# Cross attention stage of a fused decoder layer: an unrolled, software pipelined order over four pairs of batches, and keys times context as one 512-column block

## The chip, the cores and the metric

One NeuronCore of a Trainium2 chip runs the whole program. The metric is the device time of one execution in microseconds (us), median of three runs. A NeuronCore has five engines with queues of their own: TensorE (PE, matmuls into PSUM banks, with its weight loads shown as PEld), VectorE (DVE), ScalarE (ACT), GpSimd (POOL) and SyncE (SP), which here only issues DMAs. They meet at semaphores alone, and each works off its queue in order.

## The reference, cut to what matters

The layer is self attention, cross attention and a gated feed-forward network, each added to its input and normalised. The change touches the cross attention. It is linear attention over the feature axis: x has 32 batches of 64 rows by 512 columns, and the 64 rows are its channels.

```python
x = _layernorm(x + attn(x))
x = _layernorm(x + _L0_xattn_ref(x, ctx, ctx, ...))
x = _layernorm(x + ffn(x))

def _L0_xattn_ref(q, k, v, Wq, Wk, Wv, Wo, bo, g):
    qh = einsum('bcn,oc->bon', q, Wq).reshape(b, 8, 64, -1)
    kh = einsum('bcn,oc->bon', k, Wk).reshape(b, 8, 64, -1)
    vh = einsum('bcn,oc->bon', v, Wv).reshape(b, 8, 64, -1)
    qh = softmax(qh, axis=-2) * 64 ** -0.5
    kh = softmax(kh, axis=-1)
    context = einsum('bhdn,bhen->bhde', kh, vh)
    out = einsum('bhde,bhdn->bhen', context, qh).reshape(b, 512, -1)
    out = einsum('bcn,oc->bon', out, Wo) + bo[None, :, None]
    norm = maximum(sqrt(sum(out * out, axis=1, keepdims=True)), 1e-12)
    return out / norm * g * sqrt(64)
```

## The kernel before

The program has three stages, each a block with one instruction list per engine: `attention_phase` (unrolled), `cross_phase`, `feed_forward_phase` (a loop over eight tiles of 256 tokens). All start and end with every engine.

`cross_phase` works on pairs of batches, 16 pairs, one per iteration of a loop on every engine. The first iteration is written out, on most engines the last one too. Within a pair, the 512 hidden channels are four chunks of 128. For chunk j of the keys and each of the two batches b, `project_k` makes a bank of PSUM from the context (two matmuls with split operands, L1110), `max_k` on VectorE takes the row maximum (L922), `exp_k` on ScalarE writes `e` and the row sums (L829), `transpose_k` turns `e` by four transposes a batch (L1136), and `copy_k` moves the bank to `kT` (ScalarE L846, VectorE L968). `keys_ctx(i, j)` (L1154) multiplies the 128 columns of chunk j with the transposed context, both batches side by side in the two halves of 64 columns of the array; its result is G. Wv is applied afterwards: `mix` (L1166) multiplies G (copied as gT, L857) by the product of Wv and Wo, and `fold_sums` (L961) scales by the key sums into `m`.

For chunk n of the queries (chunks of tokens' features, 128 at a time), `project_q` (L1120) makes a bank a batch, `max_q` (L929) takes maxima over heads, the shift by the maximum is done on VectorE for n of 0 and 2 (L935) and by a matmul for 1 and 3 (`shift_q`, L1127). `exp_q` (L837, L841), `sum_q` and a reciprocal (L943, L946) follow, GpSimd divides (`divide`, L782), TensorE transposes, and `copy_q` (L852, L974) moves the bank to `q`. `output` (L1176) multiplies `m` and `q`, `copy_y` (L861) adds the bias, `squares` (L807) and `sum_squares` (L1183) give the norms. x and the context of the next pair are loaded by DMA, rounded on ScalarE (L881, L821) and their low part is made on GpSimd (L58).

The projections of keys and queries share four PSUM banks as two sets (`proj_bank`: set s % 2 of the chunk), the transposes have one bank a batch, and `kT` has two slots, so each keys block must come soon after its transposes. The order of the work is written by hand on every engine. On TensorE an iteration i runs the keys and most of the queries of pair i, and from pair i − 1 the last shift, the transposes of q1, q2 and q3, `mix`, `output` and `sum_squares`:

```python
project_k(i, 3); transpose_k(i, 0); output(i - 1)
project_q(i, 0); transpose_k(i, 1); keys_ctx(i, 0)
project_q(i, 1); transpose_k(i, 2); keys_ctx(i, 1)
project_q(i, 2); shift_q(i, 1); transpose_k(i, 3); keys_ctx(i, 2)
sum_squares(i - 1); project_q(i, 3); transpose_q(i, 0); keys_ctx(i, 3)
```

SyncE loads pair i + 1 once the buffers are free, in the order context, x, transposed context (`load_next`); the three feed-forward weights (1792 KB each) are issued after `load_next(0)`. After the last pair, `first_rows_*` normalise the first 256 tokens for the feed-forward stage; VectorE's L1051 is the first of that chain.

Of the kernel before, what the change touches and what calls it, by code (L numbers as in the profile page):

```python
# [643 lines left out]
def cross_phase(nc, ident, identb, x1, stats, cross, ctx_d, ctxT_d, out_y, sumsq, ffn_weights, ffn_w_in, g_d,  # L644
                g_scaled, xT_hi, xT_lo):

    w_same, w_cross, wvo, bo = cross.w_same, cross.w_cross, cross.wvo, cross.bo
    c_raw, c_split, c_in, c_rounded, c_ready = cross.c_raw, cross.c_split, cross.c_in, cross.c_rounded, cross.c_ready
    with ExitStack() as c:
# [10 lines left out]
        kT = sb("ekT", [P, 2, 2, DC, P])  # L669
# [6 lines left out]
        q_max = sb("q_max", [P, 2, XH], BF16)  # L676
        q_maxv = sb("q_maxv", [P, 2, XH])
# [12 lines left out]
        def proj_bank(s, b):  # L690
            return ps[:, 2 * (s % 2) + b, :]

        def t_bank(b):
# [20 lines left out]
        p_done, kmax_done, qmax_done, shift_done, exp_done = (sem(n) for n in (  # L714
            "p_done", "kmax_done", "qmax_done", "xshift_done", "xexp_done"))
        vshift_done = sem("vshift_done")
        sum_done, inv_done, q_ready = sem("sum_done"), sem("inv_done"), sem("q_ready")
        t_done, g_done, gT_ready = sem("xt_done"), sem("g_done"), sem("gT_ready")
        tcopy_done = [sem("tcopy_done0"), sem("tcopy_done1")]
        m_done, kinv_done, m_ready = sem("m_done"), sem("kinv_done"), sem("m_ready")  # L720
        waited, sp_waited = sem("waited"), sem("sp_waited")
        y_done, y_ready, sq_ready, sumsq_done, sumsq_ready = (sem(n) for n in (
            "xy_done", "xy_ready", "sq_ready", "sumsq_done", "sumsq_ready"))

        with nc.Block() as block:
            @block.sync
            def _(sp):
                def load_ctx(i):
                    for half in range(2):
                        sp.dma_start(c_raw[L * half:L * half + L, :, :],  # L730
                                     ctx_d[:, bass.ds(2 * i, 2), :]).then_inc(c_in, 16)

                def load_ctxT(i):
                    for b in range(2):
                        sp.dma_start(ctxT[:, :, b, :], ctxT_d[:, bass.ds((2 * i + b) * DC, DC), :]).then_inc(ctxT_in, 16)

                def load_x(i):
                    sp.wait_ge(x1_ready, i + 1)
                    sp.sem_inc(sp_waited, 1)
                    for b in range(2):  # L740
                        for half in range(2):
                            sp.dma_start(x_raw[L * half:L * half + L, b, :].unsqueeze(1),
                                         x1[L * b:L * b + L, bass.ds(i, 1), :]).then_inc(x_in, 16)

                def load_next(i):
                    sp.wait_ge(c_ready, i + 1)
                    sp.sem_inc(sp_waited, 1)
                    load_ctx(i + 1)
                    sp.wait_ge(x_ready, i + 1)
                    sp.sem_inc(sp_waited, 1)  # L750
                    load_x(i + 1)
                    sp.wait_ge(g_done, 4 * i + 4)
                    sp.sem_inc(sp_waited, 1)
                    load_ctxT(i + 1)
# [5 lines left out]
                load_next(0)  # L760

                for w, w_d in ffn_weights:
                    sp.dma_start(w[:, :, :], w_d).then_inc(ffn_w_in, 16)
                with sp.Fori(1, PAIRS - 1) as i:
                    load_next(i)

            @block.gpsimd
            def _(pool):
# [6 lines left out]
                def split_ctx(i):  # L775
# [3 lines left out]
                def divide(i, n, b):  # L779
                    pool.wait_ge(inv_done, 8 * i + 2 * n + b + 1)  # L780
                    es = e[:, n, b, :].rearrange("p (h d) -> p h d", d=HW)
                    pool.tensor_tensor(es, es, q_inv[:, n, b, :].unsqueeze(2).broadcast_to([P, XH, HW]), ALU.mult)\  # L782
                        .then_inc(q_ready, 1)

                def iteration(i, first, last):
                    if not first:
                        for b in range(2):
                            divide(i - 1, 3, b)
                        pool.wait_ge(q_ready, 8 * i)
# [3 lines left out]
                    if not first:  # L793
                        squares(i - 1)
                    if not last:
                        if not first:
                            pool.wait_ge(sq_ready, i)
                        split_ctx(i + 1)
                        pool.wait_ge(c_ready, i + 2)
                    for n in range(3):  # L800
                        for b in range(2):
                            divide(i, n, b)

                def squares(i):
                    pool.wait_ge(y_ready, i + 1)
                    ys = out_y[:, bass.ds(i, 1), :]
                    pool.tensor_tensor(square[:, :].unsqueeze(1), ys, ys, ALU.mult).then_inc(sq_ready, 1)  # L807

                iteration(0, True, False)
                with pool.Fori(1, PAIRS - 1) as i:  # L810
                    iteration(i, False, False)
                iteration(PAIRS - 1, False, True)
                for b in range(2):
                    divide(PAIRS - 1, 3, b)
                squares(PAIRS - 1)

            @block.scalar
            def _(act):
                def split_ctx(i):
                    act.wait_ge(c_in, 32 * i + 32)  # L820
# [809 lines left out]
```

## Time and profile before

| | us |
|---|---|
| median of 3 runs (lowest, highest) | 1087.68 (1086.31, 1087.78) |
| the profiled execution | 1087.67 |
| its span, first to last instruction | 1085.9 |
| busy: TensorE, VectorE, ScalarE, GpSimd | 1031.4, 672.1, 548.1, 425.5 |
| granted TensorE clock, mean | 0.980 |

Busy time of TensorE joins overlapping matmuls: one matmul's row is longer than its distance to the next, so work is compared by starts. "Idle before" is the time in which an engine did nothing before a row, with what released it. The granted clock is the share of full speed (2.4 GHz).

### The profile page before, as it was taken

How to read it: one execution, taken by the hardware profiler on the slowest of the kernel's cores; microseconds unless marked ns; L12 is line 12 of the kernel's file. 1: busy time of each engine (PE TensorE's matmuls, PEld its weight loads, DVE VectorE, ACT ScalarE, POOL GpSimd, SP SyncE). 2: the span in 40 equal slices, each digit the busy share in tenths (PEclk: the TensorE clock that was granted, in tenths of full speed). 3: DMA queues.
4: the chain of work that ended last, by engine and by line, in shares of the span. 5: the costliest groups of instructions: out<-in, count | busy, mean ns of one | idle time of the engine just before them, and what ended most of it. 6: DMA issues, size and time to landing. Idle time of an engine off the chain costs nothing. (4 is left out here: it accounts for less than half of the span.)

```text
span 1085.9 us, 24294 instructions
## 1 busy us (share of the span) xinstructions
PE 1031.4 (95%) x8928; PEld 798.2 (74%) x8928; DVE 672.1 (62%) x1341; ACT 548.1 (50%) x1147; POOL 425.5 (39%) x412
## 2 busy tenths in 40 slices
PE   5899999999978799999999999999799999999996
PEld 5788888888756577777777777776577777777774
DVE  3455455545637688888888888888534543544433
ACT  4333333333426577777777777775343433434332
POOL 4344334433343355555555555554222222222221
PEclk9999999999988899999999999999899999999999
DMA  7312202220112721122122222210000000000001
GB/s 230 81 21 59 59 4 58 59 59 2 41 30 69 252 49 48 48 48 48 48 48 56 52 60 55 48 29 1 1 1 20 0 19 19 17 2 19 19 2 39
DMA packets 47633, 49.47 MB, mean 46 GB/s; under 512 B 21728, under 2 KB 31712, under 8 KB 47584
## 3 DMA queue, kind: packets, MB, share of 16 engines
q1 hardware_dynamic: 47584, 48.78, 17.0%
q8 instruction: 35, 0.57, 0.2%
q14 instruction: 14, 0.11, 0.0%
HBM read 31.99 MB, written 4.19 MB: 33 GB/s over the span
## 5 line engine op out<-in xcount | busy, mean ns | idle before, releaser
L782 POOL TENSOR_TENSOR e<-e,q_inv 128x512 f32<-128x512 f32 x128 | 130.9, 1043 | 82.2 <-DVE q_inv L946 80.0
L1328 POOL TENSOR_TENSOR h_lo<-h,h_hi 128x256 f16<-128x256 f32 x112 | 74.9, 669 | 222.4 <-ACT h_hi L1361 221.6
L1449 DVE TENSOR_TENSOR h<-ps_c,gate 128x256 f32<-128x256 f32 x112 | 47.0, 420 | 160.5 <-ACT gate L1357 160.3
L227 POOL TENSOR_TENSOR prob<-prob,neg_max 128x512 f32<-128x512 f32 x64 | 65.4, 1042 | 193.3 <-DVE neg_max L400 193.3
L1357 ACT ACTIVATE gate<-ps_c 128x256 f32<-128x256 f32 x112 | 42.9, 383 | 190.6 <-PE ps_c L1522 190.5
L1136 PEld LDWEIGHTS ps_b<-ident,e 128*128 128x128 f32 x1024 | 120.5, 142 | 21.1 <-POOL e L782 1.7
L1136 PE MATMUL ps_b<-ident,e 128*128 128x128 f32 x1024 | 133.8, 274 | 1.3 <-POOL e L782 1.3
L1522 PE MATMUL ps_c<-x2T_hi,wg 128*128 128x256 f16 x448 | 104.6, 274 | 3.3 <-DVEq L1391 3.3
L1522 PE MATMUL ps_c<-x2T_lo,wg 128*128 128x256 f16 x448 | 104.6, 274 | 0.0
L1522 PE MATMUL ps_c<-x2T_hi,wu 128*128 128x256 f16 x448 | 104.6, 274 | 0.0
L1522 PE MATMUL ps_c<-x2T_lo,wu 128*128 128x256 f16 x448 | 104.6, 274 | 0.0
L465 PE MATMUL ps_a<-xT_hi,w_hi 128*128 128x256 f32 x256 | 76.9, 300 | 14.1 <-DVE w_lo L371 11.4
L943 DVE TENSOR_REDUCE q_sum<-e 128x8 f32<-128x512 f32 x128 | 85.9, 671 | 7.2 <-ACT e L837 7.2
L829 ACT ACTIVATE e<-ps_b,k_max 128x512 f32<-128x512 f32 x128 | 87.3, 701 | 3.4 <-DVE k_max L922 3.3
L1532 PE MATMUL ps_c<-wd,h_hi 128*128 128x512 f16 x224 | 85.0, 379 | 0.7 <-POOL h_lo L1328 0.7
L1532 PE MATMUL ps_c<-wd,h_lo 128*128 128x512 f16 x224 | 84.9, 379 | 0.0
L922 DVE TENSOR_REDUCE k_max<-ps_b 128x1 f32<-128x512 f32 x128 | 82.0, 680 | 3.6 <-PE ps_b L1110 3.6
L465 PE MATMUL ps_a<-xT_hi,w_lo 128*128 128x256 f32 x256 | 73.9, 289 | 0.0
L465 PE MATMUL ps_a<-xT_lo,w_hi 128*128 128x256 f32 x256 | 73.8, 288 | 0.0
L1154 PE MATMUL ps_b<-ekT,ctxT 128*64 128x128 f32 x1024 | 70.8, 281 | 0.0
L929 DVE TENSOR_REDUCE q_maxv<-ps_b 128x8 f32<-128x512 f32 x64 | 41.3, 685 | 46.9 <-PE ps_b L1120 45.5
L1120 PE MATMUL ps_b<-xw_same,x_split 128*128 128x512 f32 x128 | 58.1, 454 | 10.2 <-ACT e L837 6.2
(169 smaller groups left out, 2407.3 us busy)
## 6 DMA issues: line engine op xcount, KB each, us to landing
c_raw<-in_ctx SPq DMA_DIRECT2D x32, 256.0 KB, 4.0
x_raw<-y SPq DMA_DIRECT2D x64, 128.0 KB, 2.3
xT<-in_xT SPq DMA_DIRECT2D x8, 512.0 KB, 7.0
xb<-in_x SPq DMA_DIRECT2D x8, 512.0 KB, 4.5
k_diag<-kT SPq DMA_DIRECT2D x64, 64.0 KB, 2.9
ctxT<-in_ctxT SPq DMA_DIRECT2D x32, 128.0 KB, 2.4
out<-result SPq DMA_DIRECT2D x8, 512.0 KB, 2.8
wg<-in_wgT SPq DMA_DIRECT2D x1, 1792.0 KB, 9.1
```

The lines of the kernel that those rows point to most:

```text
L227: pool.tensor_tensor(scores, scores, neg_max[:, s % 4, :].unsqueeze(2).broadcast_to([P, HC, L]), ALU.add).then_inc(shift_done, 1)
L465: ins = pe.matmul(out, a, b, start=(c == 0 and k == 0), stop=(c == n - 1 and k == 2))
L782: pool.tensor_tensor(es, es, q_inv[:, n, b, :].unsqueeze(2).broadcast_to([P, XH, HW]), ALU.mult)\
L829: act.activation(e[:, j, b, :], proj_bank(j, b), ACT.Exp, bias=k_max[:, j, b, :], accum_out=k_sum[:, b, j:j + 1]).then_inc(exp_done, 1)
L922: dve.tensor_reduce(k_max[:, j, b, :], proj_bank(j, b), AX.X, ALU.max, negate=True)\
L943: dve.tensor_reduce(q_sum[:, n, b, :], e[:, n, b, :].rearrange("p (h d) -> p h d", d=HW), AX.X, ALU.add).then_inc(sum_done, 1)
L1120: ins = pe.matmul(proj_bank(n, b), x_split[:, b, P * n:P * n + P], w[:, :], start=(r == 0), stop=(r == 1))
L1136: ins = pe.transpose(t_bank(b)[:, P * r:P * r + P], e[:, slot, b, P * r:P * r + P], ident[:, :])
L1154: ins = pe.matmul(G[HW * b:HW * b + HW, P * j:P * j + P], ctxT[:, n, b, :], kT[:, j % 2, b, n, :], start=(n == 0), stop=(n == DC - 1))
L1328: pool.tensor_tensor(h_lo[:, f, :], h[:, f % 2, :], h_hi[:, f, :], ALU.subtract).then_inc(h_ready, 1)
L1522: ins = pe.matmul(GU(f)[:, TOK * k:TOK * k + TOK], w[:, cc, fs], part[:, cc, :], start=(cc == 0 and r == 0), stop=(cc == DC - 1 and r == 1))
L1532: ins = pe.matmul(down(tt), part[:, f, P * tt:P * tt + P], wd[:, f, :], start=(f == 0 and r == 0), stop=(f == FC - 1 and r == 1))
```

## The change

The cross stage has no loops any more: all 16 pairs are written out on every engine, 19 steps (`steps = range(PAIRS + 3)`). In a step four pairs are at work: `new` (its context is rounded and its x normalised), `mid` (keys, queries 0 to 2), `old` (third transpose of keys, query 3, all query transposes, keys times context, `mix`) and `done` (output, norms). `kT` has one slot that holds all four chunks, and `keys_ctx` is one block a pair with 512 moving columns. Semaphores that counted keys and queries together are split, so each wait is on a count of its own (`count(i, n, b)`); waits for buffers that the old order implied are now written. Reciprocals of the query sums are made for two batches at once. `copy_g` goes from ScalarE to VectorE. The weights of the feed-forward stage are issued right after the context of pair 1 and ahead of x of pair 1. ScalarE waits for g before its first step.

```diff
-        kT = sb("ekT", [P, 2, 2, DC, P])
+        kT = sb("ekT", [P, 2, DC, D])
-        def proj_bank(s, b):
-            return ps[:, 2 * (s % 2) + b, :]
+        k_set, q_set = (1, 0, 1, 0), (0, 1, 1, 0)
...
                 load_ctxT(0)
                 load_x(0)
                 for half in range(2):
                     sp.dma_start(g_raw[L * half:L * half + L, :], g_d).then_inc(g_in, 16)
-                load_next(0)
+                load_ctx(1)
                 for w, w_d in ffn_weights:
                     sp.dma_start(w[:, :, :], w_d).then_inc(ffn_w_in, 16)
-                with sp.Fori(1, PAIRS - 1) as i:
-                    load_next(i)
+                for i in range(1, PAIRS):
+                    load_x(i)
+                    if i < last:
+                        load_ctx(i + 1)
+                    load_ctxT(i)
...
+                def invert_q(i, n):
+                    dve.wait_ge(sum_done, count(i, n, 1))
+                    if i > 0:
+                        dve.wait_ge(q_ready, count(i - 1, n, 1))
+                    dve.reciprocal(q_inv[:, n, :, :], q_sum[:, n, :, :]).then_inc(inv_done, 1)
...
-                def keys_ctx(i, j):
-                    for b in range(2):
-                        pe.wait_ge(tcopy_done[b], 8 * i + j + 2)
-                    if j == 0:
-                        pe.wait_ge(ctxT_in, 32 * i + 32)
+                def keys_ctx(i):
+                    for b in range(2):
+                        pe.wait_ge(tcopy_done[b], k_turn[i])
+                    pe.wait_ge(ctxT_in, 32 * i + 32)
+                    if i > 0:
+                        pe.wait_ge(m_ready, 2 * i - 1)
                     for n in range(DC):
                         for b in range(2):
-                            ins = pe.matmul(G[HW * b:HW * b + HW, P * j:P * j + P], ctxT[:, n, b, :], kT[:, j % 2, b, n, :],
+                            ins = pe.matmul(G[HW * b:HW * b + HW, :], ctxT[:, n, b, :], kT[:, b, n, :],
                                             start=(n == 0), stop=(n == DC - 1))
```

TensorE's order in a step (each line under `if live(...)` of its pair, left out here), and those of ScalarE, VectorE and GpSimd:

```python
output(done); transpose_k(old, 3); project_q(old, 3); transpose_q(old, 0)
project_k(mid, 0); shift_q(old, 3); transpose_q(old, 1); keys_ctx(old); transpose_q(old, 2)
project_k(mid, 1); project_k(mid, 2); transpose_k(mid, 0); mix(old)
project_q(mid, 0); transpose_q(old, 3); project_q(mid, 1); sum_squares(done)
transpose_k(mid, 1); project_k(mid, 3); shift_q(mid, 1); transpose_k(mid, 2); project_q(mid, 2)
...
act: copy_k(old, 2, 0); exp_k(old, 3); copy_y(done); copy_k(old, 3, 0 and 1); copy_q(old, 0, 0)
     exp_q(old, 2); exp_q(old, 3); copy_q(old, 1, 0 and 1); round_x(mid); exp_k(mid, 0)
     copy_q(old, 2, 0 and 1); exp_k(mid, 1); copy_k(mid, 0, 1); exp_k(mid, 2); copy_q(old, 3, 0 and 1)
     exp_q(mid, 0); copy_k(mid, 1, 0 and 1); exp_q(mid, 1); round_c(new)
dve: max_q(old, 2); shift_q(old, 2); max_q(old, 3); copy_q(old, 0, 1); normalise(new); sum_q(old, 2)
     invert_k(old); invert_q(old, 2); max_k(mid, 0); sum_q(old, 3); invert_q(old, 3); copy_g(old)
     max_k(mid, 1); max_k(mid, 2); copy_k(mid, 0, 0); fold(old); max_q(mid, 0); shift_q(mid, 0)
     max_q(mid, 1); copy_sumsq(done); sum_q(mid, 0); max_k(mid, 3); invert_q(mid, 0); sum_q(mid, 1)
     invert_q(mid, 1); copy_k(mid, 2, 1)
pool: low_c(mid); divide(old, 1); squares(done); divide(old, 2); low_x(mid); divide(old, 3); divide(mid, 0)
```

How this moves TensorE's instructions around keys times context: in the loop before, a block of 128 columns stands between transposes (`ident`, `e`) and the next projection of queries.

```order
L1154 MATMUL ps_b<-ekT,ctxT 64x128 x8
L1118 REGISTER_ALU
L1120 MATMUL ps_b<-xw_same,x_split 128x512
L1120 MATMUL ps_b<-xw_cross,x_split 128x512
L1118 REGISTER_ALU
L1120 MATMUL ps_b<-xw_same,x_split 128x512
L1120 MATMUL ps_b<-xw_cross,x_split 128x512
L1134 REGISTER_ALU
L1136 MATMUL ps_b<-ident,e 128x128 x8
L1154 MATMUL ps_b<-ekT,ctxT 64x128 x8
```

After, the one block of 512 columns stands between transposes of queries (L1215), and the transposes behind it have a projection of keys (L1176) right behind them.

```order
L1195 MATMUL ps_b<-q_max,identb 128x512 x2
L1215 MATMUL ps_b<-ident,e 128x128 x8
L1229 MATMUL ps_b<-ekT,ctxT 64x512 x8
L1215 MATMUL ps_b<-ident,e 128x128 x8
L1176 MATMUL ps_b<-c_split,xw_same 128x512
L1176 MATMUL ps_b<-c_split,xw_cross 128x512
```

What moved: four short blocks went, one long one came, and transposes stand next to projections.

At the start of the stage on ScalarE, before the change the exponentials of the keys (L829) came first and x was rounded (L881) after four of them; g was read only after the first pair.

```order
L824 ACTIVATE ln_root<-ln_var 128x16 [waits ln_var_ready]
L829 ACT_TABLE_LOAD [waits kmax_done]
L829 ACTIVATE e,k_sum<-ps_b,k_max 128x512 [waits xsmall_in]
L829 ACTIVATE e,k_sum<-ps_b,k_max 128x512 [waits kmax_done] x3
L881 ACTIVATE x_split<-x_raw 128x1024 [waits x_in]
```

After:

```order
L825 ACTIVATE ln_root<-ln_var 128x16 [waits ln_var_ready]
L893 ACTIVATE g_scaled<-g_raw 128x1 [waits g_in,xsmall_in]
L836 ACTIVATE x_split<-x_raw 128x1024 [waits x_in]
L845 ACT_TABLE_LOAD
L845 ACTIVATE e,k_sum<-ps_b,k_max 128x512 [waits kmax_done] x4
```

What moved: g and then x stand ahead of the first exponential.

## Rows read from the trace of the kernel before

**Rows 1.** The page: busy time, share of the span, instructions of each engine.

```profile
PE 1031.4 (95%) x8928; PEld 798.2 (74%) x8928; DVE 672.1 (62%) x1341; ACT 548.1 (50%) x1147; POOL 425.5 (39%) x412
```

**Rows 2.** Windows, one iteration: length, busy of each engine, PEclk, DMA share, GB/s.

```profile
428.00:454.00 26.00, 26.00 (x226) 19.23 (x221) 22.38 (x46) 19.00 (x41) 13.95 (x11) 1.00 0.21 50
```

**Rows 3.** Timeline of TensorE, ends of the loop: start, duration, line, tiles, count.

```profile
386.61 0.50 PE L1110 MATMUL ps_b<-c_split,xw_same 128*128 128x512 f32 x1
...
750.78 0.60 PE L1127 MATMUL ps_b<-q_max,identb 128*128 128x512 bf16 x2
...
769.93 0.37 PE L1522 MATMUL ps_c<-x2T_hi,wg 128*128 128x256 f16 x1 [3.31 <-DVEq L1391]
```

**Rows 4.** Timeline of TensorE, the unrolled iteration 0.

```profile
326.23 0.79 PE L1110 MATMUL ps_b<-c_split,xw_same 128*128 128x512 f32 x1 [2.19 <-POOL half_ones L772]
...
337.97 0.80 PE L1120 MATMUL ps_b<-xw_same,x_split 128*128 128x512 f32 x1 [3.98 <-POOL x_split L58]
...
345.46 1.09 PE L1154 MATMUL ps_b<-ekT,ctxT 128*64 128x128 f32 x16
346.48 0.50 PE L1120 MATMUL ps_b<-xw_same,x_split 128*128 128x512 f32 x1
```

**Rows 5.** Timeline of ScalarE, first two iterations.

```profile
328.25 1.28 ACT L829 ACT_TABLE_LOAD   x1 [0.73 <-DVE k_max L922]
...
334.37 1.06 ACT L881 ACTIVATE x_split<-x_raw 128x1024 fp32r<-128x1024 f32 x1 [2.03 <-DMA x_raw<-y]
...
376.20 1.06 ACT L821 ACTIVATE c_split<-c_raw 128x1024 fp32r<-128x1024 f32 x1 [7.92 <-DMA c_raw<-in_ctx]
```

**Rows 6.** Timeline of SyncE's DMA issues, same stretch.

```profile
332.61 1.24 SPq L759 DMA_DIRECT2D g_raw<-in_g  x2
...
354.12 0.51 SPq L763 DMA_DIRECT2D wg<-in_wgT  x1
...
356.17 10.98 SPq L730 DMA_DIRECT2D c_raw<-in_ctx  x2
```

**Rows 7.** Timeline of TensorE, one iteration of the loop.

```profile
436.62 1.04 PE L1136 MATMUL ps_b<-ident,e 128*128 128x128 f32 x8
437.59 1.09 PE L1154 MATMUL ps_b<-ekT,ctxT 128*64 128x128 f32 x16
438.61 0.50 PE L1110 MATMUL ps_b<-c_split,xw_same 128*128 128x512 f32 x1
...
439.66 0.60 PE L1127 MATMUL ps_b<-q_max,identb 128*128 128x512 bf16 x2
440.10 1.04 PE L1136 MATMUL ps_b<-ident,e 128*128 128x128 f32 x8
440.89 0.48 PE L1110 MATMUL ps_b<-c_split,xw_same 128*128 128x512 f32 x1
...
441.44 0.39 PE L1110 MATMUL ps_b<-c_split,xw_same 128*128 128x512 f32 x1
...
441.90 1.03 PE L1136 MATMUL ps_b<-ident,e 128*128 128x128 f32 x8
...
447.57 3.65 PE L1176 MATMUL ps_b<-qs,m 128*64 128x512 f32 x16
451.15 0.50 PE L1120 MATMUL ps_b<-xw_same,x_split 128*128 128x512 f32 x1
```

**Rows 8.** Instruction fetches by DMA in 30:320 and in 378:760: packets, MB, share.

```profile
q8 instruction: 23, 0.38, 0.5%
...
q8 instruction: 2, 0.03, 0.0%
```

**Rows 9.** Timeline of ScalarE, one iteration of the loop.

```profile
440.08 1.09 ACT L841 ACTIVATE e<-ps_b 128x512 f32<-128x512 f32 x2 [1.74 <-PE ps_b L1127]
...
451.37 0.69 ACT L861 ACTIVATE cross_y<-ps_b,xbo 128x512 f32 x1 [1.02 <-PE ps_b L1176]
```

**Rows 10.** Timeline of VectorE, start of the chain behind the last pair.

```profile
758.05 0.68 DVE L1051 TENSOR_TENSOR c_raw<-ps_b,cross_y 128x512 f32<-128x512 f32 x1
```

More of the change, by code:

```diff
@@ L792, in iteration, with divide @@
                     pool.wait_ge(x_ready, i + 1)
[L793 to L802, printed above, removed]
+                def divide(i, n):
+                    pool.wait_ge(inv_done, 4 * i + n + 1)
+                    for b in range(2):
+                        es = e[:, n, b, :].rearrange("p (h d) -> p h d", d=HW)
+                        pool.tensor_tensor(es, es, q_inv[:, n, b, :].unsqueeze(2).broadcast_to([P, XH, HW]), ALU.mult)\
+                            .then_inc(q_ready, 1)
+                    pool.wait_ge(q_ready, count(i, n, 1))
@@ L815, in _ @@
-                squares(PAIRS - 1)
+                    if i > 0:
+                        pool.wait_ge(sumsq_done, i)
+                    pool.tensor_tensor(square[:, :], out_y[:, i, :], out_y[:, i, :], ALU.mult).then_inc(sq_ready, 1)
+                    pool.wait_ge(sq_ready, i + 1)
+                for step in steps:
+                    new, mid, old, done = step, step - 1, step - 2, step - 3
+                    if live(mid) and mid > 0:
+                        low_c(mid)
+                    if live(old):
+                        divide(old, 1)
+                    if live(done):
+                        squares(done)
+                    if live(old):
+                        divide(old, 2)
+                    if live(mid):
+                        low_x(mid)
+                    if live(old):
+                        divide(old, 3)
+                    if live(mid):
+                        divide(mid, 0)
@@ L1124, in shift_q @@
+                    users[q_set[n]] = ("q", i, n)
                 def shift_q(i, n):
-                    for b in (range(2) if n in tensor_shifts else ()):
-                        pe.wait_ge(qmax_done, 8 * i + 2 * n + b + 1)
-                        pe.matmul(proj_bank(n, b).rearrange("p (h d) -> p h d", d=HW), identb[:, :],
-                                  q_max[:, b, :].unsqueeze(2).broadcast_to([P, XH, HW]), start=False, stop=True,
+                    for b in range(2):
+                        pe.wait_ge(qmax_done, count(i, n, b))
+                        pe.matmul(q_bank(n, b).rearrange("p (h d) -> p h d", d=HW), identb[:, :],
+                                  q_max[:, n, b, :].unsqueeze(2).broadcast_to([P, XH, HW]), start=False, stop=True,
@@ L1237, in _ @@
                     ins.then_inc(r_spread, 1)
-                output(PAIRS - 1)
+                pe.wait_ge(ones_step, 3)
+                pe.wait_ge(cross.w_split, 4)
+                for step in steps:
+                    new, mid, old, done = step, step - 1, step - 2, step - 3
+                    if live(done) and done < last:
+                        output(done)
+                    if live(old):
+                        transpose_k(old, 3)
+                        k_turn[old] = turns[0]
+                        project_q(old, 3)
+                        transpose_q(old, 0)
+                    if live(mid):
+                        project_k(mid, 0)
+                    if live(old):
+                        shift_q(old, 3)
+                        transpose_q(old, 1)
+                        keys_ctx(old)
+                        transpose_q(old, 2)
+                    if live(mid):
+                        project_k(mid, 1)
+                        project_k(mid, 2)
+                        transpose_k(mid, 0)
+                    if live(old):
+                        mix(old)
+                    if live(mid):
+                        project_q(mid, 0)
+                    if live(old):
+                        transpose_q(old, 3)
+                        q_turn[old] = turns[0]
+                    if live(mid):
+                        project_q(mid, 1)
+                    if live(done) and done < last:
+                        sum_squares(done)
+                    if live(mid):
+                        transpose_k(mid, 1)
+                        project_k(mid, 3)
+                        shift_q(mid, 1)
+                        transpose_k(mid, 2)
+                        project_q(mid, 2)
+                for p in range(2):
+                    spread_first_norms(p)
+                output(last)
                 for p in range(2):
```

489 lines of the change are left out of this document (250 added, 239 removed).

## The prediction

> **What bounds the kernel now.** I read the page's busy shares first, then the windows, then the timeline of TensorE through one iteration of the cross loop, then the other engines around its waits. The page gives TensorE 95% of the span [rows 1]. In the window of one iteration TensorE is busy for all 26.00 us at a granted clock of 1.00 (the 2.4 GHz level), while VectorE has 22.38, ScalarE 19.00 and GpSimd 13.95 us [rows 2]. So in the loop no other engine is waited for, and what counts is how far apart TensorE starts its groups. From the first projection of iteration 2 (386.61) to the end of iteration 15 (750.78) are 364.17 us for 14 iterations, 26.01 us each [rows 3]. The two first iterations, 326.23 to 386.61, take 60.38 us: TensorE waits 3.98 us for x_split of pair 0 [rows 4], and iteration 1 is held up by ScalarE, which sat 7.92 us before it could round c_raw [rows 5] and had exponentials queued behind; that load had been issued behind the three feed-forward weights, and its issue alone took 10.98 us [rows 6]. From 750.78 to the first gate matmul at 769.93 [rows 3] is a drain of 19.15 us.
>
> **The change in the steady state.** A step issues the same groups as an iteration, except that four blocks keys times context of 16 records (8 matmuls, two records each) become one. I price by start to start distances, since durations overlap.
> (a) Keys. A block of 128 columns takes 1.02 us (437.59 to 438.61) [rows 7], four take 4.10 with their rounding. The new block has the shape of the output product (two halves of 64 columns of the array, 512 moving columns, 16 records), which takes 3.58 (447.57 to 451.15) [rows 7]: −0.52 a pair. Bounds: 3.58 above, and below 4 x 1.02 if loading weights still set the pace, that is −0.52 to 0. I take −0.52, the row of identical shape.
> (b) Neighbours. Transposes that a projection follows take 0.79 (440.10 to 440.89) and that projection 1.01 (to 441.90), together 1.80. Apart they take 0.97 (436.62 to 437.59) and 1.05 (438.61 to 439.66), some 2.01 [rows 7]. Before, two of the eight transposes of a pair stand ahead of a projection; after, six do (those of k3 ahead of q3, q0 of k0, q2 of k1, q3 of q1, k1 of k3, k2 of q2). 4 x 0.21 = −0.84. Bounds: 0 if the closeness is special to that place, −0.84 if it is general; I take −0.84, since two places show it.
> (c) k1 and k2 stand together; the second half of a projection, two matmuls, takes 0.46 (441.44 to 441.90) [rows 7], so the second projection takes about 0.94 for 1.03: −0.09.
> The step is then 26.01 − 1.45 = 24.56 us.
> The registers and branches of the loop count for nothing: in iteration 0, which is unrolled, a keys block takes 345.46 to 346.48 = 1.02 us [rows 4], the same as in the loop and as at its turn [rows 7]. The Trainium skill (Runtime: NRT & Kernel Launch, "Instruction fetch mechanics") says that a taken branch outside the fetched window costs a fetch stall. Taken at its largest, the whole 1.02 us gap at each of 14 turns, that rule would make unrolling worth 14.3 us more, 1047 us in all; the trace disagrees: two 16 KB blocks were fetched in 378 to 760 [rows 8] and the turn is no longer than any other place.
>
> **Does a wait take the place of that?** With TensorE at 24.56 us a step (0 = output of the oldest pair), I walked the other queues. VectorE keeps its four bank copies (copy_g for one of them) and has four reciprocals fewer, so it needs about 21.6 us; ScalarE loses one copy, about 18.5. Tightest places:
> - The exponentials after shift_q(1). The shift starts, the transposes follow, and the projection q2 wants the bank 1.23 us after the shift. Exactly this stands before: shift 439.66, projection 440.89, second half 441.44 [rows 7], exponentials 440.08 to 441.17 [rows 9], no idle. Slack 0.2 us.
> - The step's start. copy_y starts 3.80 us after the output product starts (451.37 against 447.57) [rows 7, 9], so ScalarE copies k3 from about 4.4 to 5.5; the next transposes want the banks at 5.38 and 5.86. The first half is copied by 4.98, the second by 5.46. Slack 0.4 us.
> - The divisions of q2 on GpSimd end near 11.3, their transposes start at 12.16. Slack 0.8 us.
> All else has over 0.5 us, so I count nothing.
>
> **Start and drain.** ScalarE now waits for g_raw before anything. It was issued at 332.61 [rows 6], and the layer norm's terms no longer stand behind two maxima, so x and g come some 1.4 us earlier; still ScalarE starts at about 334.2, rounds x until 335.3 (before it began at 334.37) and only then loads the exponential's table (1.28 us, at 328.25 before) and computes the first exponentials [rows 5]. So k2 waits until 337.3 where before it was long done; q0 starts at 340.9 (before 337.97 [rows 4]). TensorE idles for 7 us and restarts at the 1.2 GHz level, as the row at 337.97 shows with 0.80 us a matmul against 0.50 [rows 4, 7]. From there the chain maximum, exponential, copy carries step 1 to 348.1. In step 2 tk3 waits 1.4 us for its exponentials; k0 waits for low_c(1), which stands on GpSimd behind the division of q0, until 353.1, and tq1 for a division until 355.1. After that TensorE runs through. The weights are now issued near 334 instead of 354.12, and x of pair 1 behind them. Before, what stood behind them was usable 22.1 us after (354.12 to 376.20) [rows 5, 6], so x lands near 356, just as ScalarE asks for it (356.8). Step 3 starts at 371.1. The start is 44.9 us for 60.4: −15.5. Cover: if x comes 2 us late these are 2 us lost.
> 14 full steps of 24.56: 343.8 for 364.2, −20.4.
> Drain: at 714.9 step 17 begins. Nothing of a newer pair fills it: output 3.58, the four transposes, q3, shift, keys 3.58, mix, sums of squares and small waits reach the first spread bank at 16.2 us. The chain from there is unchanged, 758.05 [rows 10] to 769.93 [rows 3], 11.9 us. 28.1 against 19.15: +8.95.
> Sum: −15.5 − 20.4 + 9.0 = −26.9 us. The profiled execution took 1087.67 us for a span of 1085.9, and its time is the median's 1087.68, so 1060.8; I say **1061**.
>
> **Rivals.**
> 1. *Waits in the walk that are closer than I reckon.* 14 steps each 0.5 us longer, at copy_y or the exponentials of q1, give 1068. For: slacks of 0.2 and 0.4 us. Against: both patterns exist before without idle.
> 2. *Only the keys block pays.* If the loop was bound by TensorE anyway and neighbours give nothing, the steps give 0.52 x 14 = 7.3 instead of 20.4: 1074. This is also the case that the pipelining doesn't do what its name says. Against: the 0.79 + 1.01 places [rows 7].
> 3. *Slower: code fetch.* The cross stage's code runs once instead of being looped. A step has about 350 matmul and weight records, some 1.4 blocks. The attention stage, unrolled, fetched 23 blocks in 290 us [rows 8]. If a fetch stalled TensorE, 17 steps would pay; from 26.9 / 17 = 1.6 us a step, 1.1 us a block, the gain is gone, and at twice that the time is 1115. Against: in the unrolled iteration 0 the groups keep their 1.02 us [rows 4].
> 4. *Better:* start waits are smaller than walked (the division and low_c order), 1055.
>
> **How the numbers follow.** Forecast 0.55 (1057 to 1064), rival 1 0.18, rival 2 0.13, rival 4 0.08, rival 3 0.06, of which 0.04 end slower. The range 1053 to 1073 holds the forecast, rivals 1 and 4 and about half of rival 2; left out is some 0.13. A measurement of this kernel can tell 0.2%, 2.2 us, from no change. Faster 0.94, same 0.02, slower 0.04.
>
> **What would show it.** Right: in the window of one step TensorE busy throughout, starts of the output product 24.56 us apart, the keys block 3.58 long, transposes before a projection 0.79; output(0) near 371, the first gate matmul near 743. Wrong: idle before TensorE's groups that recurs each step and names ScalarE or VectorE (rival 1), step length 25.5 with no idle (rival 2), idle with "issue" and gaps at fixed numbers of instructions (rival 3), ScalarE waiting for the DMA of x_raw of pair 1 for over 2 us.

## The result and the profile after

The changed kernel takes 1064.03 us (median of four runs, 1063.73 to 1064.61) where the kernel before takes 1086.99 beside it: a ratio of 0.977, interval 0.976 to 0.979, 2.3% faster. The prediction was 1061, range 1053 to 1073. The span of its profiled execution is 1061.9 us, 24.0 less than the 1085.9 before.

The page, busy time of each engine (against [rows 1]), then the window of one step (against [rows 2]):

```profile
PE 1009.1 (95%) x8160; PEld 755.7 (71%) x8160; DVE 659.2 (62%) x1274; ACT 552.8 (52%) x1150; POOL 425.5 (40%) x412
```

```profile
421.00:445.77 24.77, 24.77 (x174) 16.70 (x172) 21.66 (x43) 19.23 (x41) 14.10 (x13) 1.00 0.23 54
```

TensorE is busy for the whole of a step, at a granted clock of 1.00, as it was busy for the whole of an iteration. So no wait took the place of another in the steady state, and the gain there is a shorter sequence on TensorE. The timeline of TensorE through one step (start, duration, line, tiles, count), against [rows 7]:

```profile
470.11 3.65 PE L1251 MATMUL ps_b<-qs,m 128*64 128x512 f32 x16
473.70 1.09 PE L1205 MATMUL ps_b<-ident,e 128*128 128x128 f32 x8
474.55 0.48 PE L1187 MATMUL ps_b<-xw_same,x_split 128*128 128x512 f32 x1
...
475.57 1.03 PE L1215 MATMUL ps_b<-ident,e 128*128 128x128 f32 x8
476.36 0.47 PE L1176 MATMUL ps_b<-c_split,xw_same 128*128 128x512 f32 x1
...
477.36 0.61 PE L1195 MATMUL ps_b<-q_max,identb 128*128 128x512 bf16 x2
477.81 1.04 PE L1215 MATMUL ps_b<-ident,e 128*128 128x128 f32 x8
478.77 3.65 PE L1229 MATMUL ps_b<-ekT,ctxT 128*64 128x512 f32 x16
482.36 1.09 PE L1215 MATMUL ps_b<-ident,e 128*128 128x128 f32 x8
483.21 0.48 PE L1176 MATMUL ps_b<-c_split,xw_same 128*128 128x512 f32 x1
...
493.77 0.48 PE L1187 MATMUL ps_b<-xw_same,x_split 128*128 128x512 f32 x1
...
494.88 3.65 PE L1251 MATMUL ps_b<-qs,m 128*64 128x512 f32 x16
```

From output product to output product a step is 24.77 us (the 14 full steps sum to 346.75), where the iteration was 26.01. Summing start to start distances by kind of group over one iteration of the timeline before and one step after shows where the 1.24 us went:

| groups in a pair | before, us | after, us | difference |
|---|---|---|---|
| keys times context (4 blocks, now 1) | 4.10 | 3.59 | −0.51 |
| transposes (8) | 7.37 | 6.83 | −0.54 |
| projections (8) | 8.25 | 8.16 | −0.09 |
| sums of squares | 0.91 | 0.81 | −0.10 |
| output, mix, two shifts | 5.38 | 5.38 | 0.00 |

The start of the stage on TensorE, against [rows 4]:

```profile
337.21 0.79 PE L1176 MATMUL ps_b<-c_split,xw_same 128*128 128x512 f32 x1 [7.29 <-ACT e L845]
...
340.64 0.78 PE L1187 MATMUL ps_b<-xw_same,x_split 128*128 128x512 f32 x1
...
349.39 0.66 PE L1205 MATMUL ps_b<-ident,e 128*128 128x128 f32 x4 [1.31 <-ACT e L845]
...
353.06 0.50 PE L1176 MATMUL ps_b<-c_split,xw_same 128*128 128x512 f32 x1 [0.16 <-POOL c_split L58]
...
355.78 3.65 PE L1229 MATMUL ps_b<-ekT,ctxT 128*64 128x512 f32 x16
```

k2 waits 7.29 us for the first exponentials, which ScalarE makes only after g and x. The first output product starts at 371.03; before, the first was at 361.94, but the second only 33.60 us later. That 33.60 was the wait of c_raw behind the weights; now x of pair 1 stands behind them. On SyncE and ScalarE, against [rows 5, 6]:

```profile
333.51 0.60 SPq L766 DMA_DIRECT2D wg<-in_wgT  x1
...
337.63 9.64 SPq L757 DMA_DIRECT2D x_raw<-y  x4
```

```profile
356.44 1.08 ACT L836 ACTIVATE x_split<-x_raw 128x1024 fp32r<-128x1024 f32 x1
```

The issue of x_raw takes 9.64 us, yet ScalarE rounds it without idle before. The drain, from the last full step's output product to the first gate matmul:

```profile
717.78 3.65 PE L1251 MATMUL ps_b<-qs,m 128*64 128x512 f32 x16
...
740.76 1.11 PE L1316 MATMUL ps_b<-ident,c_raw 128*128 128x128 f32 x8 [2.56 <-DVE c_raw L1077]
741.71 0.95 PE L1259 MATMUL ps_b<-half_ones,square 128*128 128x2 f32 x8
745.96 0.37 PE L1596 MATMUL ps_c<-x2T_hi,wg 128*128 128x256 f16 x1 [3.31 <-DVEq L1465]
```

It takes 28.18 us, for 19.15 behind the last shift before [rows 3]. Behind the gate matmul both kernels take 316.0 us.

### The profile page after: what moved, and what is told of

It reads as the page before. It is cut to its first block and busy times, and to the rows that moved or that the text cites. A ratio compares the mean times of both kernels' runs of the same rounds, so it can differ in the third digit from the quotient of the medians.

```text
span 1061.9 us, 21774 instructions
## 1 busy us (share of the span) xinstructions
PE 1009.1 (95%) x8160; PEld 755.7 (71%) x8160; DVE 659.2 (62%) x1274; ACT 552.8 (52%) x1150; POOL 425.5 (40%) x412
## 3 DMA queue, kind: packets, MB, share of 16 engines
q1 hardware_dynamic: 47584, 48.78, 17.4%
## 5 line engine op out<-in xcount | busy, mean ns | idle before, releaser
L869 ACT ACTIVATE qs<-ps_b 128x512 f32<-128x512 f32 x112 | 61.8, 600 | 36.2 <-PE ps_b L1215 36.2
L964 DVE TENSOR_REDUCE q_sum<-e 128x8 f32<-128x512 f32 x128 | 80.4, 670 | 0.0
L1205 PEld LDWEIGHTS ps_b<-ident,e 128*128 128x128 f32 x512 | 59.4, 145 | 20.1 <-issue 12.4
L1215 PEld LDWEIGHTS ps_b<-ident,e 128*128 128x128 f32 x512 | 58.5, 141 | 20.9 <-issue 10.7
L1205 PE MATMUL ps_b<-ident,e 128*128 128x128 f32 x512 | 68.8, 278 | 1.7 <-ACT e L845 1.3
L1215 PE MATMUL ps_b<-ident,e 128*128 128x128 f32 x512 | 67.6, 274 | 0.1
```

The lines of the kernel that those rows point to most:

```text
L869: act.activation(q[:, b, :, P * n:P * n + P], t_bank(b).rearrange("p (j n) -> p j n", n=P), ACT.Copy).then_inc(tcopy_done[b], 1)
L964: dve.tensor_reduce(q_sum[:, n, b, :], e[:, n, b, :].rearrange("p (h d) -> p h d", d=HW), AX.X, ALU.add).then_inc(sum_done, 1)
L1205: ins = pe.transpose(t_bank(b)[:, P * r:P * r + P], e[:, j, b, P * r:P * r + P], ident[:, :])
L1215: ins = pe.transpose(t_bank(b)[:, P * r:P * r + P], e[:, n, b, P * r:P * r + P], ident[:, :])
```

## The experiments

The stage begins up to a few us earlier or later from execution to execution, since the attention stage ahead of it varies. So beside the ratio to the kernel before each run is read by two distances within the stage on TensorE: from its first projection of keys to the first gate matmul ("stage": 443.70 before, 419.72 after), and from output product to output product ("step"). Its two ends vary too where the instructions are the same, with the moment at which TensorE's granted clock falls (last section): up to the first output product the changed kernel takes 44.79 us and a_mix 44.15, and from the last full step's output product to the gate matmul 28.18 and 29.29, though its edit is worth only 0.04 us in the first and nothing in the second. So a difference of 1 to 2 us in "stage" alone says little, while the steps repeat to 0.02 us.

| run | ratio, interval | stage, us | step, us |
|---|---|---|---|
| b_unroll | 1.000 (0.999 to 1.001) | 443.78 | 26.01 |
| b_join | 0.998 (0.997 to 1.000) | 440.88 | 25.84 |
| b_weights | 0.992 (0.990 to 0.994) | 434.95 | 26.01 |
| b_keys1 | 0.995 (0.993 to 0.998) | 440.33 | 25.64 |
| b_keys1w | 0.986 (0.983 to 0.989) | 429.35 | 25.62 |
| a_keys4 | 0.979 (0.976 to 0.981) | 421.24 | 24.83 |
| a_mix | 0.976 (0.975 to 0.978) | 419.62 | 24.73 |
| a_start | 0.976 (0.973 to 0.978) | 417.00 | 24.77 |
| a_wlate | 0.978 (0.976 to 0.981) | 420.38 | 24.77 |
| a_best | 0.975 (0.973 to 0.976) | 416.23 | 24.77 |
| a_slack1 | 0.980 (0.978 to 0.982) | 423.58 | 24.93 |
| a_slack2 | 0.985 (0.983 to 0.987) | 429.63 | 25.47 |

**The loop alone.** In the kernel before, only the loops became Python loops, the order stayed.

```diff
-                with pe.Fori(1, PAIRS) as i:
+                for i in range(1, PAIRS):
```

> The kernel before with its five loops of the cross stage written out, in the old order. Theory (TensorE's groups are packed, the loop costs nothing): same as before within 0.2%, 1087 us, iterations 26.01 us apart. Rival (a taken branch costs a fetch stall, so that unrolling gives part of the gain): up to 1.02 us an iteration less, down to 1073 us. Rival (straight code must be fetched and stalls): longer, with idle before TensorE's groups at fixed counts of instructions.

Nothing changed: 26.01 us a step, stage 443.78 for 443.70. In 378 to 760 it fetched 27 blocks of instructions where the loop had fetched two [rows 8]. Neither the turn of the loop nor the fetching of unrolled code costs anything that can be seen, so rival 3 falls. The Trainium skill (Runtime: NRT & Kernel Launch, "Instruction fetch mechanics") says that a taken branch outside the fetched window stalls; no such stall shows here. The prediction put up to 14.3 us on it, and the stage is 0.08 us longer, not shorter.

**Neighbours alone.** In the kernel before, each keys block went ahead of the transposes of the next chunk instead of behind them, so that the transposes of k1 and k2 stand ahead of a projection and those of k3 ahead of the sums of squares. Only the first of the three moves is shown.

```diff
-                    transpose_k(i, 1)
                     keys_ctx(i, 0)
+                    transpose_k(i, 1)
```

> The kernel before; on TensorE alone the keys blocks 0, 1 and 2 change places with the transposes next to them, so that the transposes of k1 and k2 have a projection right behind them. No work and no other engine's order changes. Theory (transposes followed by a projection save 0.21 us): 0.42 us less a pair, iterations 25.6 us apart, 1081 us. Rival (the gain of the change is the overlap of four pairs, neighbours do nothing): 1087 us, or more if the copies of the transposes now come late for a keys block.

A step lost 0.17, not 0.42. Its timeline of TensorE:

```profile
450.97 0.50 PE L1120 MATMUL ps_b<-xw_same,x_split 128*128 128x512 f32 x1
...
452.10 1.09 PE L1154 MATMUL ps_b<-ekT,ctxT 128*64 128x128 f32 x16
453.12 1.09 PE L1136 MATMUL ps_b<-ident,e 128*128 128x128 f32 x8
453.97 0.48 PE L1120 MATMUL ps_b<-xw_same,x_split 128*128 128x512 f32 x1
...
455.09 1.09 PE L1154 MATMUL ps_b<-ekT,ctxT 128*64 128x128 f32 x16
```

The projection ahead of a keys block takes 1.13 instead of 1.02, the transposes behind one 0.85 instead of 0.79. So it isn't the projection behind transposes alone that makes them short. What costs is each edge of a narrow group, one whose stationary operand has 64 columns (keys, mix, output; 128*64 or 64*64 in the rows): transposes ahead of one take 0.97, 0.18 more than 0.79; a projection ahead of one 1.12, 0.10 more; transposes behind one 0.06 more. Narrow groups aren't the only ones with such a price: transposes behind a keys block take 0.93 ahead of the sums of squares (128*128, two moving columns) for 0.85 ahead of a projection.

**One keys block alone,** in the old loop and order, at the place of the fourth; and the same with the weights issued early.

```diff
-        kT = sb("ekT", [P, 2, 2, DC, P])
+        kT = sb("ekT", [P, 2, DC, D])
...
-                    keys_ctx(i, 0)
...
-                    keys_ctx(i, 3)
+                    keys_ctx(i)
```

> The kernel before, looped and in its old order on every engine, with the one 512-column keys block a pair at the place of the fourth block (kT with room for four chunks). What a narrow block costs behind transposes goes three times, and transposes then have projections behind them. Theory A (the gain in the steady state is TensorE's row of groups alone, the new order of the other engines earns nothing): iterations near 25.0 us apart without idle, 1072 us. Theory B (without the short blocks between them, transposes and projections of the old order come too close for ScalarE's copies and VectorE's maxima; the pipelining over four pairs is what keeps TensorE fed): idle of 0.5 to 1 us an iteration appears before TensorE's groups and names ScalarE, VectorE or GpSimd, iterations 25.5 to 26 us apart, 1079 to 1087 us.

25.64 us a step: 0.37 of the 1.24, with idle that names ScalarE, as Theory B has it. The three short blocks that went had covered something, as the timeline of TensorE shows:

```profile
504.33 1.04 PE L1136 MATMUL ps_b<-ident,e 128*128 128x128 f32 x8
505.75 0.50 PE L1120 MATMUL ps_b<-xw_same,x_split 128*128 128x512 f32 x1 [0.38 <-ACT e L837]
```

These transposes and the wait behind them take 1.42 us from start to start where 0.79 would do: the projection of q2 now stands 2 us closer behind that of q0 and waits for ScalarE's exponentials (L837) to free the bank. With the smaller delays behind it (1.09 for 1.01 on that projection, 1.01 for 0.97 on the transposes ahead of the keys block) waits take 0.75 us a step. Without them, by this estimate, the old order would be at 24.9, close to the changed kernel's 24.77: in the steady state the new order is worth mainly these waits. The transposes ahead of the sums of squares take 0.87 here, which is the edge named above and not a wait.

**The weights alone.** In the kernel before, the three weights were issued behind the context of pair 1 instead of behind all its loads.

```diff
                     load_ctx(i + 1)
+                    if isinstance(i, int) and i == 0:
+                        for w, w_d in ffn_weights:
+                            sp.dma_start(w[:, :, :], w_d).then_inc(ffn_w_in, 16)
...
                 load_next(0)
-
-                for w, w_d in ffn_weights:
-                    sp.dma_start(w[:, :, :], w_d).then_inc(ffn_w_in, 16)
```

> The kernel before with the three feed-forward weights issued right after the context of pair 1, ahead of x of pair 1. Theory (some 7 us of the gain at the start are the wait of ScalarE for c_raw of pair 2 behind the weights): that wait of 7.9 us and TensorE's idle of 6.2 us in iteration 1 go, and with them the restart at the lower clock, 1080 us. Rival (the weights collide with x of pair 1 in their place): a wait for x_raw of several us in iteration 1, 1084 to 1087 us.

> The same with the feed-forward weights issued right after the context of pair 1. Theory A: the gains of both edits add, 1063 us, as fast as the whole change. Theory B: some 9 us under b_keys1, 1070 to 1078 us.

The 33.60 between the first two output products became 26.01, and the stage lost 8.75 us, with nothing of the pipelining. With the keys block it lost 14.35; its median is 1074.31 us, as Theory B has it. So some 14 of the 24 us come without the new order; it adds 9.6: 14 steps of 0.85 make 12.0, and the two ends together, 72.97 for 70.60 us, give 2.4 back.

**Width against number of groups.** In the changed kernel, the keys block as four blocks of 128 columns one behind the other.

```diff
+                    for j in range(DC):
                         for n in range(DC):
                             for b in range(2):
-                                ... G[HW * b:HW * b + HW, :], ctxT[:, n, b, :], kT[:, b, n, :]
+                                ... G[HW * b:HW * b + HW, P * j:P * j + P], ctxT[:, n, b, :], kT[:, b, n, P * j:P * j + P]
```

> The changed kernel, its keys block cut into four of 128 moving columns at the same place, 64 records for 16. Theory (the weight load of 64 columns sets 64 ns a record at 128 columns): the block takes 4.10 for 3.58 us, 0.52 us a pair, 1072 us. Rival (the width is worth nothing, the array is busy as long): 3.6 us and 1064 us.

```profile
504.44 3.71 PE L1230 MATMUL ps_b<-ekT,ctxT 128*64 128x128 f32 x64
508.09 1.09 PE L1215 MATMUL ps_b<-ident,e 128*128 128x128 f32 x8
```

The rival holds: 64 records of 128 columns take 3.65 us (504.44 to 508.09), 16 records of 512 take 3.59. The width of the block is worth 0.06 us; that four blocks took 4.10 before is the cost of entering each of them anew. Loading the weights does not set the pace of this group.

**Moving one edge.** In the changed kernel, mix ahead of the transposes of k0.

```diff
                         project_k(mid, 2)
-                        transpose_k(mid, 0)
                     if live(old):
                         mix(old)
+                    if live(mid):
+                        transpose_k(mid, 0)
```

> In the changed kernel mix of the old pair goes ahead of the transposes of k0 instead of behind them: k1, k2, mix, transposes, q0. Theory A (each group with 64 stationary columns costs at its two edges: about 0.10 us on the projection ahead of it, 0.06 on the transposes behind it, and 0.17 on transposes ahead of it): k2 0.93 becomes 1.03, mix stays 0.90, the transposes 0.97 become 0.85, q0 1.04 becomes 1.02, so a step 24.73 us. Theory B (the prediction's rule: transposes that a projection follows take 0.79 and the projection 1.01): 0.97 becomes 0.79 and 1.04 becomes 1.01, a step 24.56 us. If copies come late instead, the step is longer than 24.77 with idle that names ScalarE or VectorE. The time is 1063 to 1064 by A, 1061 by B.

A step takes 24.73 us, Theory A to the hundredth; the prediction's rule would have 24.56. The timeline of TensorE:

```profile
508.82 0.40 PE L1176 MATMUL ps_b<-c_split,xw_same 128*128 128x512 f32 x1
...
509.84 0.97 PE L1240 MATMUL ps_b<-wvo,gT 64*64 64x64 f32 x32
510.75 1.09 PE L1205 MATMUL ps_b<-ident,e 128*128 128x128 f32 x8
511.60 0.48 PE L1187 MATMUL ps_b<-xw_same,x_split 128*128 128x512 f32 x1
```

k2 starts behind k1's 508.82 and takes 1.02 ahead of mix; the transposes behind mix take 0.85 and not 0.79, although a projection follows them.

**The slack at the step's start.** One, then two needless copies of 128 by 512 on ScalarE per full step, behind copy_y and ahead of the copies of k3.

```diff
                         copy_y(done)
+                        if 0 < done < last:
+                            for t in range(1):
+                                act.activation(junk[t][:, :], wvo[:, :, :].rearrange("p h c -> p (h c)"), ACT.Copy)
```

> One needless ScalarE copy of 128 by 512 per step (some 0.6 us busy, about 0.57 from start to start), set right behind copy_y and so ahead of the two copies of k3, in the 14 full steps. The prediction reckoned 0.4 us of slack there. Theory A (that slack is right): each step is 0.15 to 0.2 longer, 24.95 us, 2 to 3 us in all, 1066.5 us, with a short idle that names ScalarE before the transposes of q0. Theory B (more than 0.57 us of slack): 24.77 us a step and 1064.

> Two such copies per step, some 1.15 us. Theory A: each step 0.7 to 0.75 longer, 25.5 us, 10 us in all, 1074.5 us. Theory B: less than 0.5 us longer a step, under 1071 us. With the run of one copy this gives the slack as a number: 1.15 less the lengthening of a step.

The timeline of ScalarE with one, then with two copies:

```profile
478.74 0.69 ACT L881 ACTIVATE cross_y<-ps_b,xbo 128x512 f32<-128x512 f32 x1 [1.78 <-PE ps_b L1255]
479.33 0.62 ACT L904 ACTIVATE junk<-wvo 128x512 f32<-128x512 f32 x1
479.85 0.59 ACT L863 ACTIVATE ekT<-ps_b 128x512 f32<-128x512 f32 x1
```

```profile
476.60 1.14 ACT L904 ACTIVATE junk<-wvo 128x512 f32<-128x512 f32 x2
477.64 1.07 ACT L863 ACTIVATE ekT<-ps_b 128x512 f32<-128x512 f32 x2
```

A delay of 0.52 us lengthens a step by 0.16, one of 1.04 us by 0.70: the slack is 0.36 and 0.34 us, for 0.4 in the prediction, Theory A both times. In the second TensorE idles 0.44 us ahead of the transposes of q0. The profile mostly names GpSimd there, but the division that it ends then is that of q1; that of q0 had been done for 4.7 us, and what the transposes wait for is ScalarE's copy of k3 (477.64) out of their bank.

**The start.** Two edits of the changed kernel and both together: ScalarE computes the exponentials of k0 and k1 of pair 0 ahead of x, and reads g a step later (a_start); the weights go behind the loads of pair 2 (a_wlate).

```diff
-                act.wait_ge(g_in, 32)
-                act.activation(g_scaled[:, :], g_raw[:, :], ACT.Copy, scale=float(L) ** 0.5).then_inc(g_ready, 1)
...
+                    if mid == 0:
+                        exp_k(0, 0)
+                        exp_k(0, 1)
+                    if old == 0:
+                        act.wait_ge(g_in, 32)
```

```diff
                 load_ctx(1)
-                for w, w_d in ffn_weights:
-                    sp.dma_start(w[:, :, :], w_d).then_inc(ffn_w_in, 16)
...
                     load_ctxT(i)
+                    if i == 2:
+                        for w, w_d in ffn_weights:
+                            sp.dma_start(w[:, :, :], w_d).then_inc(ffn_w_in, 16)
```

> The changed kernel with ScalarE's start repaired: the exponentials of the first two key chunks of pair 0 come before x is rounded, and g is read one step later. Theory (the start lost time to the exponentials that stood behind g, x and the table load; TensorE sat 7.3 us): k2 starts near 331 instead of 337.2, q0 is then bound by x near 337.5 instead of 340.6, so output(0) starts some 3 us earlier, near 368, and the whole takes 1061 us. Rival (the start is bound by x through GpSimd and by the divisions of step 2 anyway): the same 1064 us.

> The changed kernel with the feed-forward weights issued only after the loads of pair 2, where no step waits for what stands behind them for most of 25 us. Theory (in the change x of pair 1 lands just as ScalarE asks for it, so the weights cost nothing where they are): output(0) near 371 and 1064 us. Rival (x of pair 1 behind the weights still costs the start 1 us or more): 1062 us or less.

> Both start edits together: ScalarE computes the exponentials of k0 and k1 of pair 0 before it rounds x and reads g a step later (alone it gave 2.7 us at output(0) and then waited 3.19 us for x of pair 1), and the feed-forward weights are issued behind the loads of pair 2, so that x of pair 1 no longer stands behind them. Theory A (the two waits stand one behind the other on the same chain): output(0) near 365.5, 24.77 us a step, 1058 to 1060 us, ratio to the kernel before 0.973 to 0.975. Theory B (GpSimd's x_split and low_c, not x, set the end of step 2 by then): output(0) stays at 368.4 and the time at 1062.

From the first projection to the first output product the changed kernel takes 44.79 us; a_start takes 41.97, a_wlate 43.81, a_best 41.23. So the exponentials' place is worth some 2.8 us of the 7.29 us wait. a_wlate's gain of 0.98 can't be put down to the weights: a_mix has them where the changed kernel has them and is still 0.64 faster there. What both have is the clock. Their first projection of q0 runs at full speed, where the changed kernel's, shown above at 340.64 with 0.78 us, runs at the lower level. First a_mix, then a_wlate:

```profile
341.34 0.53 PE L1187 MATMUL ps_b<-xw_same,x_split 128*128 128x512 f32 x1
```

```profile
339.19 0.48 PE L1188 MATMUL ps_b<-xw_same,x_split 128*128 128x512 f32 x1
```

VectorE's second maximum of q0 then starts 0.68 us (a_mix) and 0.96 us (a_wlate) sooner after the first projection, long before x of pair 1 is asked for, and nothing later adds to it. In the changed kernel ScalarE rounded x of pair 1 without idle, and a_wlate's median is 1064.51 for 1064.03: so the weights cost nothing measurable where they are, as the theory has it. a_start, which asks for x earlier, then shows this on ScalarE:

```profile
356.38 1.06 ACT L836 ACTIVATE x_split<-x_raw 128x1024 fp32r<-128x1024 f32 x1 [3.19 <-DMA x_raw<-y]
```

Taking this wait away in a_best gives 0.7 us, not 3.2. On TensorE it came through ScalarE's queue: the exponentials of k0, which free the banks of k2, stood behind the rounding. k1 and k2 take 2.60 us from start to start in a_start (first three rows) and 1.94 in a_best (last two), and the transposes behind them 1.04 for 0.97; these 0.73 us are the whole of the 0.7. The idle column shows only 0.17 of them, since a matmul's row is longer than its distance to the next.

```profile
356.81 0.48 PE L1183 MATMUL ps_b<-c_split,xw_same 128*128 128x512 f32 x1
...
358.16 0.50 PE L1183 MATMUL ps_b<-c_split,xw_same 128*128 128x512 f32 x1 [0.17 <-ACT e L845]
...
359.41 1.11 PE L1212 MATMUL ps_b<-ident,e 128*128 128x128 f32 x8
```

```profile
357.59 0.48 PE L1184 MATMUL ps_b<-c_split,xw_same 128*128 128x512 f32 x1
...
359.53 1.04 PE L1213 MATMUL ps_b<-ident,e 128*128 128x128 f32 x8
```

GpSimd was in time even with the wait: it had completed x_split by 359.96, and q0 of pair 1, its first reader, starts at 361.36. So Theory A, by which the start would shrink by some 3 us more, is wrong in size, and the time of 1061.66 is what Theory B gave. No run moved GpSimd's low parts and divisions, which Theory B names. By its stage a_best is 3.5 us shorter than the changed kernel, with the same drain of 28.18; the intervals of the two ratios (0.973 to 0.976 and 0.976 to 0.979) just meet. a_wlate lost 1.56 us in the drain, where the clock was lower (last section).

## Why the prediction was right, and where it was off

**The sum:** start −15.6 (−15.5 predicted), 14 steps −17.4 (−20.4), drain +9.0 (+9.0), together −24.0 for −26.9. The miss lies in the step alone.

**Bound in the steady state:** right. TensorE has no idle in a step. The slack at the step's start, 0.4 us in the walk, measured 0.35; that of the exponentials after the shift, 0.2, was not measured, but nothing waits there. Rival 1 has no share. ScalarE's work a step was reckoned at 18.5 us and is 19.23, without harm.

**(a) Keys, −0.52:** the number is right (−0.51), its reason isn't. It was given as the difference of shapes, with a bound of 0 "if loading weights still set the pace". Blocks of 128 columns standing together cost only 0.06 us more than one of 512 (a_keys4); the rest is the edges of three groups that are no longer there.

**(b) Neighbours, −0.84, and (c), −0.09:** this is the step that failed, by size. Measured are −0.54 on transposes, −0.09 on projections and −0.10 on the sums of squares, which the prediction had not priced: −0.73 for −0.93. The two places that gave 0.79, the one in [rows 7] and this one, have no group of 64 columns on either side:

```profile
444.80 1.04 PE L1136 MATMUL ps_b<-ident,e 128*128 128x128 f32 x8
445.59 0.48 PE L1110 MATMUL ps_b<-c_split,xw_same 128*128 128x512 f32 x1
```

Four of the eight after have an output, keys or mix beside them (0.85, 0.97, 0.85, 0.96), and the last projection stands ahead of the output product (1.11 for 1.01). The rule "a projection follows" fell in b_join and a_mix. What holds is the price of an edge, times their number: six such groups before, three after. The 0.21 us that the step was mis-sized make 2.9 us in 14 steps, which is nearly the whole distance from 1061 to 1064.

**Loop costs nothing:** right (b_unroll). Two instruction fetches in 378 to 760 before [rows 8] became these in 378 to 746 after, and the steps don't feel them:

```profile
q8 instruction: 21, 0.34, 0.4%
```

**Rival 2, only the keys block pays:** half of it is real, in another kernel. In the old order the block gives 0.37 and not 0.52, since q2 then waits for ScalarE. The prediction's table of slacks was made for the new order alone and didn't ask what the old one would have done.

**Start, −15.5:** right at nearly every place that was named. k2 at 337.3 (337.21), q0 at 340.9 (340.64), tk3's wait 1.4 (1.31), k0 at 353.1 (353.06), step 3 at 371.1 (371.03). x of pair 1 came without idle, as reckoned from the 22.1 us. b_weights shows that 8.75 us of it are the place of the weights and none of the pipelining.

**Drain, 28.1:** right, 28.18 us.

That both ends agree to 0.1 us is in part luck: with nearly the same instructions, a_mix's start was 0.64 us shorter and its drain 1.1 us longer, with nothing but the moments at which the clock rose and fell to tell them apart.

## What to carry to other kernels

Price a TensorE sequence by start to start distances for each pair of neighbouring groups, and look at which group stands on both sides before a distance is called typical; a narrow group between transposes paid at each of its edges, and merging such groups paid more than widening them. Before merging blocks, ask what the removed ones covered: here a bank wait on ScalarE of 0.6 us stood right behind them, and the new order was worth what it hides. And test the small edit alone first: one move of three weight loads gave over a third of the gain of a rewrite of all queues.

## What the runs showed of the hardware

Edges: with fp32 operands, transposes of 8 records take 0.79 us ahead of a projection or a shift and 0.97 ahead of a group with 64 stationary columns, and 0.85 behind one. Ahead of the sums of squares, which aren't narrow, they take 0.93 behind a keys block. Why isn't settled; no run tells the width of the stationary operand from the kind of matmul around it.

The clock in the drain: before the last transposes TensorE idles 2.56 us in the changed kernel and in a_wlate. In the changed kernel they then take 1.11 us, in a_wlate, with the same work ahead of them, 1.97, and the window 738 to 742 shows granted clocks of 1.00 and 0.54:

```profile
738.00:742.00 4.00, 1.44 (x14) 1.21 (x12) 3.53 (x9) 1.50 (x4) 1.04 (x1) 1.00 0.00 0
```

```profile
738.00:742.00 4.00, 3.39 (x16) 3.38 (x16) 1.91 (x4) 1.19 (x2) 0.00 (x0) 0.54 0.00 0
```

```profile
738.61 1.97 PE L1317 MATMUL ps_b<-ident,c_raw 128*128 128x128 f32 x8 [2.56 <-DVE c_raw L1078]
```

The drain is 29.74 us there for 28.18. The weights aren't what did it: a_mix has them in the changed kernel's place and the same drain, and there the clock fell in the middle of the transposes. They take 1.30 us from start to start, for 0.95 in the changed kernel and 1.76 in a_wlate, and the drain takes 29.29:

```profile
740.23 1.51 PE L1317 MATMUL ps_b<-ident,c_raw 128*128 128x128 f32 x8 [2.56 <-DVE c_raw L1077]
```

The clock falls to 0.50 in every one of these drains, behind the same idle times. From the last full step's output product the fall comes after 24.9 us in the changed kernel, when TensorE has nothing left to do, after 23.5 in a_mix and after 22.7 in a_wlate. The earlier it falls, the longer the drain. It moves from run to run although these edits leave the instructions of the drain as they are; what sets its moment no run shows.

A load behind the weights pays at its issue: x_raw is issued in 2.45 us when nothing large stands ahead of it, and in 9.64 us right behind the three weights; in b_weights in 7.21. In a_wlate x of pair 3 stands behind them instead and is issued in 12.86, and the steps stay at 24.77 us.
